# The last head pair's probabilities turned by DMA transposes in place of TensorE transposes

## The edit

For the last pair alone, the exponentials are scaled by 2^15 over the row sum and split into two fp16 planes (high by ScalarE, low by VectorE) instead of being scaled in place. SyncE issues four DMA transposes, one for each head and plane, 128x1152 fp16 each, from SBUF to SBUF. ScalarE and VectorE copy the turned planes into the operands of the values products, and the factor 2^15 is taken out when the two halves of the result are added. The last weight load now stands behind the first two DMA transposes in SyncE's program. The values operand `vp` loses its zero slot and its second odd high slot, so GpSimd has one copy less in each pair. Small tables and the bias row share one buffer with the planes. TensorE's order of the last part is changed.

```diff
-        vp = sb("vp", [P, 2, NT, 6 * D], F32R)
+        vp = sb("vp", [P, 2, NT, 4 * D], F32R)
@@ SyncE
+            def turn(h):
+                sp.wait_ge(plane_hi_done, NT * (h + 1))
+                sp.dma_start_transpose(turned_hi[:, h, :, :, :].rearrange("p b m q -> p (b m) q"),
+                                       plane_hi[:, h, :, :].rearrange("p b n -> p (b n)"))\
+                  .then_inc(turned_hi_landed[h], 16)
+                sp.wait_ge(plane_lo_done, NT * (h + 1))
+                sp.dma_start_transpose(turned_lo[:, h, :, :, :].rearrange("p b m q -> p (b m) q"),
+                                       plane_lo[h].rearrange("p b n -> p (b n)"))\
+                  .then_inc(turned_lo_landed[h], 16)
             for t in range(2 * RING, TILES):
+                if t == TILES - 1:
+                    turn(0)
                 load_tile(t, t % RING)
...
+            turn(1)
@@ GpSimd
-            pool.wait_ge(probs_ready, 2 * NT * PAIRS)
@@ ScalarE
+            def high_planes(places):
+                for place in places:
+                    i = ROW_TILES[place]
+                    act.wait_ge(inv_ready, place + 1)
+                    nc.scalar.activation(plane_hi[:, i % 2, i // 2, :], probs[:, i, :], ACT.Copy, scale=row_inv[:, i:i + 1])\
+                        .then_inc(plane_hi_done, 1)
+            def turned_high(groups):
+                for g in groups:
+                    h, m = divmod(g, NT)
+                    act.wait_ge(turned_hi_landed[h], 16)
+                    act.wait_ge(pv_done, 2 * NT * (PAIRS - 1) + g - NT + 1)
+                    nc.scalar.activation(pt_hi[:, g % 3, :].rearrange("p (b q) -> p b q", b=NT),
+                                         turned_hi[:, h, :, m, :], ACT.Copy).then_inc(pt_hi_done, 1)
-            exps(a)
+            exps(a, range(0, 3))
+            high_planes(range(0, 2))
+            exps(a, range(3, 4))
+            high_planes(range(2, 3))
+            exps(a, range(4, 5))
+            high_planes(range(3, 4))
+            exps(a, range(5, 6))
+            high_planes(range(4, 6))
             act.wait_ge(tile_done, WO_TILE)
             for i in range(RING):
                 if i == 1:
-                    pt_high(a, (0, 1))
                     att_high(a - 1)
                 if i == 2:
-                    pt_high(a, (4, 5))
-                    att_half_out(a, 0)
+                    turned_high(range(0, NT))
                 if i == 3:
-                    att_half_out(a, 1)
+                    att_half_out(a, 0, scale=1.0 / UP)
+                    turned_high(range(NT, 2 * NT))
+                    att_half_out(a, 1, scale=1.0 / UP)
                     att_high(a)
                 high_part(LAST_TILES + i, i, LAST_TILES // RING + 1)
-                if i == 1:
-                    pt_high(a, (2, 3))
@@ VectorE
-            attention(a)
-            pt_low(a, (4,))
-            add_halves(a, 0)
-            pt_low(a, (5,))
-            add_halves(a, 1)
+            dve.wait_ge(pt_ready, 2 * NT * a)
+            add_halves(a - 1, 1)
+            for place in range(4):
+                mask_scores(a, place)
+            invert(a, (0, 1))
+            mask_scores(a, 4)
+            invert(a, (2,))
+            low_planes((0, 1))
+            mask_scores(a, 5)
+            for place in range(NT, 2 * NT):
+                invert(a, (place,))
+                low_planes((place - 1,))
+            low_planes((5,))
+            turned_low(range(0, NT))
+            add_halves(a, 0, scale=1.0 / UP)
+            turned_low(range(NT, 2 * NT))
+            add_halves(a, 1, scale=1.0 / UP)
@@ TensorE
-            project(0, 2)
-            project(1, 2)
-
-            pe.wait_ge(masked, 2 * NT * PAIRS)
-            transposes(a, 0)
-            project(0, 3)
-            transposes(a, 1)
-            for g in range(4):
-                values(a, 1, g)
-                transposes(a, g + 2)
-                project(*((1, 3), (0, 4), (1, 4), (0, 5))[g])
-            values(a, 1, 4)
+            for k in range(2, 4):
+                project(0, k)
+                project(1, k)
+
+            pe.wait_ge(masked, 2 * NT * a + 2)
+            for k in range(4):
+                project(2, k, left)
+            for g in range(NT):
+                values(a, 1, g)
+            project(0, 4)
+            project(1, 4)
+            for g in range(NT, 2 * NT):
+                values(a, 1, g)
+            project(0, 5)
             project(1, 5)
-            values(a, 1, 5)
             pe.wait_ge(sum_done, 2 * a + 1)
-            project(2, 0)
-            project(2, 1)
-            project(2, 2)
+            for k in range(4):
+                project(2, k, slice(1, 3))
...
-                for k in range(3, KT):
+                for k in range(4, KT):
```

More of the change, by code:

```diff
@@ L63 @@
 NEG = -3.0e38
+UP = float(1 << 15)
 SCALE = 1.0 / 8.0
@@ L95, in gnn_layer @@
         v2 = v2_flat.rearrange("p (n f) -> p n f", n=NT)
-        vp = sb("vp", [P, 2, NT, 6 * D], F32R)
-        EVEN_HIGH, EVEN_LOW, ODD_LOW, ODD_HIGH, ZERO, ODD_AGAIN = range(6)
+        vp = sb("vp", [P, 2, NT, 4 * D], F32R)
+        HIGH, LOW = range(2)
         probs_flat = shared[:, NT * F:NT * F + 2 * NT * N]
@@ L105, in gnn_layer @@
         res = sb("res", [P, NT, F], F32)
-        row = sb("row", [P, F], F32)
+        scratch = sb("scratch", [P, 3 * 2 * NT * N // 2], F32)
+        tables, used = [], 0
+        for width in (F, P, 3 * CHUNKS, 2 * P, P, CHUNKS, CHUNKS, CHUNKS, 5 * CHUNKS, CHUNKS):
+            tables.append(scratch[:, used:used + width])
+            used += width
+        row, zeros, ec_flat, er_flat, er_key_flat, key, cell_flat, cell_value, one_value_flat, n_later = tables
+        ec = ec_flat.bitcast(I32).rearrange("p (a c) -> p a c", a=3)
+        er = er_flat[0:CHUNKS, :].bitcast(I32).rearrange("c (a e) -> c a e", a=2)
+        er_key = er_key_flat[0:CHUNKS, :]
+        cell = cell_flat.bitcast(I32)
+        one_value = one_value_flat.rearrange("p (v c) -> p v c", v=5)
+        planes = [scratch[:, NT * N * i:NT * N * (i + 1)].bitcast(FP16) for i in range(3)]
+        plane_hi = planes[0].rearrange("p (h b n) -> p h b n", h=2, b=NT)
+        turned_hi, turned_lo = (p.rearrange("p (h b m q) -> p h b m q", h=2, b=NT, m=NT) for p in planes[1:])
         bcol = sb("bcol", [P, L1_TILES + 2 * PAIRS], F32)
@@ L113, in gnn_layer @@
         h_hi_flat, h_lo_flat = (h[:, :, :].rearrange("p b n -> p (b n)") for h in (h_hi, h_lo))
+        plane_lo = [v2[:, h, 0:NT * N // 2].bitcast(FP16).rearrange("p (b n) -> p b n", b=NT) for h in range(2)]
         def w_part(t, s, cols):
@@ L137, in gnn_layer @@
         unread = res_flat[:, GE:2 * GE].bitcast(mybir.dt.uint8).rearrange("p (s e) -> p s e", s=8)
[L138 to L144, removed]
         ew, ew_abs, ew_exp, ew_ln, ew_pos, soft = (
             sb(n, [P, ETYPES], F32) for n in ("ew", "ew_abs", "ew_exp", "ew_ln", "ew_pos", "soft"))
-        zeros = sb("zeros", [P, P], F32)
         att_half, att_sum = (sb(n, [P, N], F32)[:, :] for n in ("att_half", "att_sum"))
@@ L161, in gnn_layer, with pt_bank @@
         ROW_TILES = (0, 2, 4, 1, 3, 5)
-        def pt_bank(a, g):
-            if isinstance(a, int) and a == PAIRS - 1:
-                return bank[(2, 3)[g % 2]]
+        def pt_bank(g):
             return bank[(0, 2, 1)[g % 3]]
@@ L172, in v_pair, with v_slots @@
             return v2[:, :, ds(a * P, P)].rearrange("p n (h d) -> p n h d", h=2)
-        def v_slots(par, first, last):
-            step = last - first
-            return vp[:, par, :, :].rearrange("p n (z d) -> p n z d", z=6)[:, :, first:last + 1:step, :]
+        def v_slots(par, which):
+            return vp[:, par, :, :].rearrange("p n (h z d) -> p n h z d", h=2, z=2)[:, :, :, which, :]
         raw_loaded = [sem(f"raw_loaded{s}") for s in range(RING)]
@@ L212, in gnn_layer @@
             sem(n) for n in ("pt_ready", "pt_hi_done", "pt_lo_done", "pv_done"))
+        inv_ready, plane_hi_done, plane_lo_done = (
+            sem(n) for n in ("inv_ready", "plane_hi_done", "plane_lo_done"))
+        turned_hi_landed, turned_lo_landed = (
+            [sem(f"{n}{h}") for h in range(2)] for n in ("turned_hi_landed", "turned_lo_landed"))
         half_done, sum_done = sem("half_done"), sem("sum_done")
@@ L330, in v_low @@
                 pool.wait_ge(vp_hi_done, a + 1)
-                highs, lows = v_slots(par, EVEN_HIGH, ODD_HIGH), v_slots(par, EVEN_LOW, ODD_LOW)
+                highs, lows = v_slots(par, HIGH), v_slots(par, LOW)
                 for n in range(NT):
[L333 to L336, removed]
+                    ins = nc.gpsimd.tensor_tensor(lows[:, n, :, :], v_pair(a)[:, n, :, :],
+                                                  highs[:, n, :, :].bitcast(F32), ALU.subtract)
+                ins.then_inc(vp_done, 1)
             def att_low(a):
@@ L470, in evacuate, with att_half_out @@
```

(60 more changed lines are left out.)

## What the kernel has to compute

```python
q = x @ wq.T + bq;  k = x @ wk.T + bk;  v = x @ wv.T + bv
q2 = (q @ wiq.T + biq).reshape(N, H, D).transpose(1, 0, 2)
k2 = (k @ wik.T + bik).reshape(N, H, D).transpose(1, 0, 2)
v2 = (v @ wiv.T + biv).reshape(N, H, D).transpose(1, 0, 2)
mask = _build_mask(edge_index, edge_type, edge_type_weights, x.dtype)
scores = jnp.einsum('hnd,hmd->hnm', q2, k2) * scale + mask[None]
attn = jax.nn.softmax(scores, axis=-1)
out = jnp.einsum('hnm,hmd->hnd', attn, v2)
out = out.transpose(1, 0, 2).reshape(N, OUT_F)
return out @ wo.T + bo
# then: x = _layernorm(x + that)
```

## Where the time went without the edit

| | |
|---|---|
| median of 3 runs | 294.86 us (294.46 to 295.31) |
| the profiled execution's own time | 295.16 us |
| its span | 293.4 us |
| TensorE matmul busy | 286.8 us, 98% |
| VectorE, ScalarE, GpSimd busy | 65%, 54%, 47% |
| chain that ended last | PE 98%, DVE 1% |
| TensorE busy in 250 to 290 us | 5.00 us of each 5 us |
| ScalarE: exponential of 128x384 (L494) | 607 ns |
| ScalarE: copy of a turned 128x384 tile (L504) | 486 ns |
| VectorE: low part of a turned tile (L787) | 553 ns |

### Profiler output for the unedited kernel

How to read it: one execution, slowest core, us unless ns; L and a number is a source line. 1 busy time by engine, 2 the same in 40 slices (tenths; PEclk the granted TensorE clock), 3 DMA queues, 4 the chain that set the end, 5 groups by cost and what they waited for, 6 DMA issues and landing times.

```text
span 293.4 us, 5231 instructions
## 1 busy us (share of the span) xinstructions
PE 286.8 (98%) x1674; PEld 268.0 (91%) x1674; DVE 191.6 (65%) x481; ACT 157.6 (54%) x304; POOL 137.9 (47%) x122
## 2 busy tenths in 40 slices
PE   8999999999999999999999999999999999999992
PEld 8999999999999988888999999999999998788882
DVE  5889967566766673325167778787868686952184
ACT  5954323442344342421087777777777777673432
POOL 2000745546556551556755354636363637845500
PEclk9999999999999999999999999999999999999997
DMA  7959864472664339845120303131212222410013
GB/s 269 326 155 359 285 203 154 143 214 82 205 216 135 120 108 345 299 143 163 63 71 18 128 25 121 41 103 44 99 59 84 69 74 71 150 69 2 0 71 143
DMA packets 14030, 39.83 MB, mean 136 GB/s; under 512 B 3168, under 2 KB 4032, under 8 KB 13888
## 3 DMA queue, kind: packets, MB, share of 16 engines
q1 hardware_dynamic: 11904, 38.19, 38.5%
q0 software_dynamic: 1680, 0.62, 1.1%
q10 hardware_dynamic: 432, 0.85, 0.8%
HBM read 37.44 MB, written 2.21 MB: 135 GB/s over the span
## 4 chain that ended last, share of the span: by engine, by line
PE 98%; DVE 1%; ACT 0%; issue 0%
PE bank L892 23%; PE bank L883 19%; PE bank L885 18%; PE bank L884 18%; PE bank L998 6%; PE bank L981 5%; PE bank L969 5%; PE bank L908 3%; PE bank L901 1%; ACT res L577 0%; DVE stats L857 0%; DVE res L856 0%; DVE mean_var L859 0%; ACT std L572 0%; DVE zeros L594 0%
## 5 line engine op out<-in xcount | busy, mean ns | idle before, releaser
L354 POOL DMA_INDIRECT mask_cells<-cell_value,cell x48 | 54.9, 1145 | 73.4 <-DMA mask_cells<-cell_value,cell 30.7
L325 POOL TENSOR_TENSOR w_lo<-w_raw,w_hi 128x1024 fp32r<-128x1024 f32 x18 | 42.9, 2404 | 45.5 <-DVE shared L780 40.9
L409 ACT ACTIVATE w_hi<-w_raw 128x1024 fp32r<-128x1024 f32 x49 | 51.3, 1053 | 20.1 <-PE bank L892 15.1
L883 PE MATMUL bank<-x_hi,w_hi 128*128 128x384 f32 x176 | 58.8, 334 | 0.0
L884 PE MATMUL bank<-x_lo,w_hi 128*128 128x384 f32 x176 | 58.8, 334 | 0.0
L885 PE MATMUL bank<-x_hi,w_lo 128*128 128x384 f32 x176 | 58.8, 334 | 0.0
L604 DVE TENSOR_TENSOR w_lo<-w_raw,w_hi 128x1024 fp32r<-128x1024 f32 x31 | 37.8, 1223 | 17.1 <-ACT w_hi L409 16.0
L883 PE MATMUL bank<-h_hi,w_hi 128*128 128x384 f32 x128 | 47.2, 368 | 0.0
L452 ACT ACTIVATE h_hi<-bank,bcol 128x384 f32 (+1 forms) x24 | 14.0, 583 | 54.5 <-PE bank L885 49.2
L885 PE MATMUL bank<-h_hi,w_lo 128*128 128x384 f32 x128 | 43.1, 337 | 0.0
L884 PE MATMUL bank<-h_lo,w_hi 128*128 128x384 f32 x128 | 42.9, 335 | 0.0
(11 more groups left out here) (102 smaller groups left out, 520.9 us busy)
## 6 DMA issues: line engine op xcount, KB each, us to landing
w_raw<-weights SPq DMA_DIRECT2D x53, 512.0 KB
shared<-key_rows SPq DMA_DIRECT2D x6, 512.0 KB
shared<-start SPq DMA_DIRECT2D x5, 320.0 KB, 6.0
res<-x_rows SPq DMA_DIRECT2D x1, 1536.0 KB, 7.2
out<-res SPq DMA_DIRECT2D x6, 256.0 KB, 2.0
mask_cells<-cell_value,cell POOLq DMA_INDIRECT x48
shared<-start ACTq DMA_DIRECT2D x2, 320.0 KB, 5.0
mask_cells<-mask SPq DMA_DIRECT2D x1, 576.0 KB, 6.1
```

The source lines that it names most:

```text
L325: nc.gpsimd.tensor_tensor(lo, w_raw[:, s, cols], hi.bitcast(F32), ALU.subtract)\
L354: nc.gpsimd.indirect_dma_start(out=mask_cells, out_offset=bass.IndirectOffsetOnAxis(ap=cell[:, c:c + 1], axis=0), in_=cell_value[:, c:c + ...
L409: nc.scalar.activation(w_part(t, s, slice(0, F))[0], w_raw[:, s, :], ACT.Copy).then_inc(w_hi_done, 1)
L883: pe.matmul(out_ps, w_hi[:, s, cols], moving_hi, start=(k == 0), stop=False)
```

## A guess before measuring

The prediction took TensorE to bound the kernel where the change acts: 294.9 us, less 2.4 us for the removed transposes, plus 0.1 us for small stalls, gave 292.6 us, range 291.6 to 295.2 us.

## Timing with the edit

Change in run time: -0.33%.

The changed kernel takes 293.93 us (median of 20 runs, 293.47 to 294.61) where the kernel before, run beside it, takes 294.87 us (20 runs). The ratio is 0.9967, with a 95% interval of 0.996 to 0.9974: 0.94 us faster, two fifths of the 2.3 us that were forecast. The profiled execution took 293.82 us, with a span of 292.1 us where the kernel before had 293.4 us.

A forecast was written before the change was run, and what follows sets the result against it.

The forecast's parts named there:

- TensorE bounds this part, so the end moves by what TensorE loses: From 250 to 290 us TensorE was taken as always busy; the end moves by its loss, less any new wait.
- the work behind TensorE's last matmul stays as it is: At the kernel's end, what follows TensorE's last matmul was claimed unchanged, with no time added or removed.
- only in another order: In TensorE's last part, the values products and all output projections were claimed to stay, merely reordered.
- The transposes cost 2.4 us: Last pair: removing 18 TensorE transposes in six groups, 0.39 us each, was claimed to save 2.4 us.
- Stalls of 0.1 us: An allowance of 0.1 us for small stalls, added to the forecast time.
- The four DMA transposes fit into their time: Ahead of the last pair's values products: some 7 us for the first two, 8 us for the second; 3 us each fits.
- two plain loads of 512 KB landed in 2.69 us: Profile reading used to price the DMA transposes, whose planes have 288 KB each, at even 3 us each.
- VectorE's scaling of two tiles, 2.81 us, is gone: Ahead of the last pair's planes, the 2.81 us scaling was claimed removed; first head's planes complete at 256 to 256.6 us.
- The strongest way to slower: Last pair's DMA transposes take 6 us each in sequence: about 12 us idle, 304 us; slower overall had chance 0.16.

## Looking back

### Why the prediction was right in its direction and too large

**TensorE bounds this part, so the end moves by what TensorE loses.** This was right in the middle of the stage and wrong at its end. The step that failed is "the work behind TensorE's last matmul stays as it is", with the one before it, that the projections stay, "only in another order". Behind TensorE's matmuls follow the layer norms of the three node blocks, on VectorE with short square roots on ScalarE, and they can start only when node block 0's last projection is done. The new order puts the projections of four feature tiles of node block 2 ahead of that point, where it was three: 1.4 us of TensorE's work moved from behind the layer norms' start to ahead of it. VectorE's chain from its first add to its last takes 9.17 us (277.55 to 286.72 us), while TensorE's last matmul starts 8.2 us after that first add. So VectorE set the end, and 0.63 us of TensorE's gain never arrived: counted from the first projection after the last scores, its last matmul started 1.75 us sooner (34.11 us for 35.86), and VectorE's last add 1.12 us sooner (35.06 us for 36.18).

This is the main cause of the shortfall, and it was shown from both sides. With the two quarter pieces of the fourth tile (0.7 us) put back behind the start of the layer norms, the changed kernel's ratio to the kernel before went from 0.9967 to 0.9949, and the last add came 0.32 us behind the last matmul in place of 0.95 us. The intervals of the two ratios overlap a little; the distance in the traces does not vary: 0.95 us in two traces of the changed kernel, 0.32 us in two with the pieces put back. With only that 1.4 us of projections moved ahead, and the transposes left on TensorE, the kernel before became slower by 0.6 us (ratio 1.0019, 1.001 to 1.0028), with 0.95 us between last matmul and last add.

It could have been read before. In the kernel before VectorE idled only 0.69 us ahead of its last add, so 0.7 us is all that the layer norms' start could lag behind TensorE's gain, and the new order let it lag by 1.4 us. The prediction took TensorE to be busy throughout up to 290 us; its last matmul started at 287.73 us, and in the stretch from 285 to 290 us TensorE was busy for 3.01 us of 5.

**The transposes cost 2.4 us.** Mis-sized: 2.0 us. The 0.39 us a group was the distance from the first weight load of a transposes group to the next projection's load; but part of such loads runs under the matmul before. One turn of values, transposes and projection took 2.07 us, and 1.74 us without a wait when the transposes were left out: 0.33 us a group. The chain of waits of the kernel before shows that 0.33 us as well. With the transposes left out in the old order the kernel gained only 0.8 us, because TensorE then waited for GpSimd's split of a weight tile; this is a wait that the changed kernel does not have.

**Stalls of 0.1 us.** Mis-sized too: about 0.3 us. The twelve values products of the last pair took 2.43 us in the chain, where undisturbed ones take 0.35 us a pair, 2.10 us. The first six took 1.29 us for 1.05, because ScalarE's copies of the turned tiles stood behind a weight split: with the three copies moved ahead of it they took 1.05 us. The second six took 1.14 us, and here it was VectorE's copies of the low plane, which had waited 0.45 us for the DMA transpose: about 0.1 us is the most that the transposes' landing cost.

**The four DMA transposes fit into their time.** Right in the outcome, but for that 0.1 us, and with less room than was forecast. They landed 3.4, 3.2, 5.1 and 4.6 us after issue, all above the 3 us used. That 3 us leaned on "two plain loads of 512 KB landed in 2.69 us", which is a misread row: it is SyncE's issuing of the two loads, some 0.33 us each and about 2.4 us apart, and not their landing. The first head's planes were done near 257.7 and 259.2 us and not at 256 to 256.6, the second's near 261.3 and 261.9 and not near 260. So the first two had 6.4 and 4.9 us up to the first values product, for the 7 forecast. That they still fitted owes something to luck.

That VectorE's scaling of two tiles, 2.81 us, is gone from ahead of the planes held for the instruction and not for its wait. A TENSOR_SCALAR on 128x2 numbers took 2.23 us in its place, from 252.89 to 255.12 us, where the other four of that line took 0.15 us; GpSimd's two weight splits stand in this row and end at 255.09 us:

```profile
250.32 4.77 POOL L351 TENSOR_TENSOR w_lo<-w_raw,w_hi 128x1024 fp32r<-128x1024 f32 x2 [0.69 <-ACT w_hi L433]
```

The Trainium skill says, in "SBUF — State Buffer", section "Who interferes with whom", that a tensor_scalar of VectorE can run in a mode that needs the pair of ports shared with GpSimd, and that the engine that issues first holds the pair for its whole instruction while the other is blocked. The trace agrees: GpSimd's second split, 2.4 us long, had begun near 252.7 us, and VectorE's instruction ended 0.03 us behind it. No run here took GpSimd's instruction away.

**The sum, corrected.** -1.98 us for the transposes, +0.33 us of waits, +0.63 us of VectorE's backlog: -1.02 us. The two traces have -1.12 us from the first projection after the scores to the last add, so 0.1 us stays unexplained. The 20 runs gave -0.94 us, with an interval of about 0.8 to 1.2 us. The traces' spans differ by 1.3 us. Of that, 0.2 us lies ahead of the first projection after the scores: it starts at 251.4 to 251.7 us in four traces that have the changed setup and at 251.9 to 252.1 us in three that have the old one. Whether the change does this was not tested, and the sum above leaves it out.

**The strongest way to slower,** DMA transposes of 6 us each one after another, did not come: the second pair was issued while the first was on its way, and none took longer than 5.1 us.

### What to carry to other kernels

An engine that is busy for 98% of the span can still hand the chain to another at the end. When work is moved between "ahead of the first result" and "behind it", compare two lengths: what the busy engine has left after its first result, and what the follower (here the layer norm) needs from there; the end is set by the longer one, and its slack is the idle time ahead of the follower's last instruction. Price work to be removed by the period of the loop that holds it, not by the gap between two rows of its weight loads, and expect that it may have been hiding other waits.

### What the runs showed of the hardware

Four DMA transposes of 128x1152 fp16 from SBUF to SBUF, 288 KB each, in one queue and partly in flight together, landed 3.2 to 5.1 us after issue in four traces. SyncE took 1.3 to 1.4 us to issue one, and 2.1 to 2.6 us for the last. TensorE's matmuls kept their distance next to them: in the changed kernel the 512-wide ones started 0.23 us apart from 261.8 to 263.8 us, as they did at 254 to 255 us in the kernel before, at a granted clock of 1.00.

A TENSOR_SCALAR of VectorE on two numbers a partition took 2.23 us, fifteen times the 0.15 us of the others of its line, in all four traces of the changed kernel and its variants. Each time it ended 0.02 to 0.03 us behind GpSimd's weight split that had begun ahead of it. The cause is read from this timing and not from a run without the split. It suggests that a tiny instruction can be held as long as a large one: in the kernel before, the two 128x384 scalings at the same place took 2.81 us, and two others of that line 0.75 us.
